# Up products of batch 0 in single matmuls between transposed scores, and its turns, gate and weightings one key tile earlier

## The chip, the cores and the metric

The kernel runs on 1 core of one Trainium2 chip. The metric is the device time of one execution in microseconds. Before the change the median of 3 runs is 396.58 us (395.40 to 396.65).

## The reference

Input x is 2 batches of 512 tokens of 128 numbers. Four blocks follow one another, each with a residual:

```
x = x + xattn0(layernorm(x), ctx)    # 16 heads of 64, masked, context of 154 tokens
x = x + moe0(layernorm(x))           # 8 experts (top 2) and a shared one, SiLU, hidden 128
x = x + xattn1(layernorm(x), ctx)    # 8 heads of 64
x = x + block(layernorm(x))          # self-attention and experts, below
# block(h):
  q, k, v = LN(h; g1, b1) @ Wq, Wk, Wv           # 16 heads of 8
  h = h + softmax(q k^T / sqrt(8)) v @ Wo
  t = LN(h; g2, b2)
  cw = softmax of the top 2 of t @ Wg, spread over 8 experts
  h + sum_e cw[e] * (relu(t @ W1[e]) @ W2[e])    # hidden 64 each
```

The change lies in the last block: the expert part of batch 0, which runs beside the last two units of the self-attention.

## The kernel before

The program is written out by hand as one instruction stream for each engine. Each stream runs in order, and semaphores join them. PE does matmuls and transposes, ACT exponentials and evictions, DVE reductions and elementwise work, POOL some small statistics, SP the DMAs of the stacks and of the output.

The self-attention has 8 units, (batch, group of 4 heads); units 0 to 3 are batch 0, units 4 to 7 batch 1. A unit has 4 key tiles kt. In each, PE writes four transposed score tiles j = 0 to 3, 128 keys by 512 queries (L788), ACT takes the exponential of each (L1093), and PE multiplies the exponentials of the key tile before with the values, in two halves of 8 matmuls (`values`, L730). In key tile 1 both halves of key tile 0's values come together (16 matmuls), with `back(u - 1)`, the transposes of the unit before (L748). Score maxima, which softmax subtracts, come from `score_pair` (PE, L717) and `pair_maxima` (DVE, L1468) up to a unit ahead; POOL splits them, PE turns them (`maxima`, L740), ACT copies them (L1069) and SP writes them into the stacks, on which the next unit's scores wait (`mrow_ready`).

PSUM has six areas. S0 and S1 have two banks each, T0, T1, C0 and C1 one each. `claim(ring, key)` gives PE the next area of a ring and makes it wait until the last reader of that area has freed it. The ring "W" (T0, T1, C1) takes the transposed scores, the ring "S" (S0, S1) takes score pairs, `back`, and before the change the up products, gate and weightings. C0 holds a unit's sum of values.

The experts of batch 0 are laid between units 6 and 7 by `ffn1_first(u, kt)`, called at the end of each key tile on PE, ACT and DVE, where u counts from unit 6:

- (0, 1): `xt(4, 0)`, four transposes of the normalised tokens `xh` (L328) and their eviction to `xT` on ACT (L853). DVE makes `xh` with `normalise(4, 0)` (L1153), at the end of unit 6's key tile 0.
- (0, 2): `gate(1, 0)`, eight small matmuls (L534), then logits on DVE; the exponential on ACT (L994) and the ranking on DVE (L1356 to L1384) are at (0, 3).
- (0, 3) and (1, 0): `up1(0, 0)` and `up1(0, 1)`, each two f32 matmuls of 512 columns (L552) into the two banks of an S area, and one ReLU of 128x1024 on ACT (L1007).
- (1, 1): `weight_rows(0)`, the turned top-2 weights (PE L591, ACT copy L1012).
- (1, 2) and (1, 3): `weights(0, e)`, four matmuls that spread the weights (L601), and on DVE the product with the hidden values (L1405).

After unit 7 come its `back`, the output projection of batch 1, the down products of batch 0 (`downs`, L612), and then the experts of batch 1, one step waiting on the other, to the end.

## Time and profile before

| | us |
|---|---|
| median of 3 runs | 396.58 |
| the profiled execution | 396.47 |
| its span | 394.7 |
| PE busy | 357.5 (91%) |
| DVE busy | 278.4 (71%) |
| ACT busy | 240.4 (61%) |

About 1.8 us of the execution lie outside the span. The mean granted clock of PE is 0.983 of full speed, and it is 1.00 from 280 us to the end. PE is the engine with the most work, but its share is an average over stages. In the stage of the change (about 340 to 366 us of the span) PE and ACT hand the W ring's three areas back and forth.

### The profile page before, as it was taken

The numbers are of one execution on the slowest core, as the hardware profiler recorded it, in microseconds if no ns is written. First come the engines' busy times: TensorE is split into PE (matmuls) and PEld (weight loads), VectorE is DVE, ScalarE is ACT, GpSimd is POOL, SyncE is SP. The second block draws the span as 40 slices with busy tenths as digits, with TensorE's granted clock in tenths as the row PEclk, the third lists the DMA queues.
The fourth block names the chain that finished last, engine by engine and source line by source line (L and its number), as shares of the span: only waits on it lengthen the run. The fifth ranks groups of instructions, "written<-read, shape, count | busy, mean of one in ns | idle before, by whom it ended". The sixth has DMA issues, their size and how long they took to land.

```text
span 394.7 us, 7668 instructions
## 1 busy us (share of the span) xinstructions
PE 357.5 (91%) x2761; PEld 227.7 (58%) x2761; DVE 278.4 (71%) x849; ACT 240.4 (61%) x697; POOL 52.4 (13%) x91
## 2 busy tenths in 40 slices
PE   6799999999999999897999889886889998898996
PEld 2366886778888666784778676232223343332644
DVE  2376988679888544886678777877899969741363
ACT  2356897767978556233667672144788888777130
POOL 3000480002000010021740202000000001100110
PEclk9999999999999999999599999998999999999999
DMA  7950000000000000000000029014230000000001
GB/s 167 279 129 1 2 2 1 2 2 1 2 2 1 2 0 2 0 2 0 3 0 2 0 84 226 14 41 151 51 83 2 3 1 2 2 1 2 0 27 28
DMA packets 15172, 13.03 MB, mean 33 GB/s; under 512 B 3040, under 2 KB 13503, under 8 KB 15135
## 3 DMA queue, kind: packets, MB, share of 16 engines
q1 hardware_dynamic: 14286, 11.51, 11.6%
q10 hardware_dynamic: 849, 1.04, 1.1%
q8 instruction: 22, 0.36, 0.4%
q14 instruction: 15, 0.12, 0.1%
HBM read 8.80 MB, written 3.67 MB: 32 GB/s over the span
## 4 chain that ended last, share of the span: by engine, by line
PE 62%; DVE 25%; ACT 7%; issue 3%; DMA 2%; POOL 0%; SPq 0%; DVEq 0%; ACTq 0%; POOLq 0%
PE pC L437 8%; PE pC L730 6%; DVE mx L1468 6%; PE pS L405 6%; PE pT L414 5%; ACT R L1093 4%; PE pT L390 3%; PE pS L543 3%; DVE prob L1239 3%; DVE x L1395 3%; PE pS L377 2%; PE pS L717 2%; PE pT L788 2%; PE pC L447 2%; DVE prob L1218 2%
## 5 line engine op out<-in xcount | busy, mean ns | idle before, releaser
L1468 DVE TENSOR_REDUCE mx<-pS 128x2 f32<-128x1024 f32 x64 | 74.4, 1217 | 10.5 <-PE pS L717 10.4
L911 ACT ACTIVATE prob<-prob,nm 128x154 f32<-128x154 f32 x128 | 52.6, 414 | 4.6 <-DVE nm L1218 4.6
L1093 ACT ACTIVATE R<-pT 128x512 f32<-128x512 f32 x84 | 47.6, 605 | 11.0 <-PE pT L788 10.0
L437 PE MATMUL pC<-space,turned 128*128 128x128 f32 x384 | 51.6, 278 | 0.0
L437 PEld LDWEIGHTS pC<-space,turned 128*128 128x128 f32 x384 | 47.6, 195 | 0.5 <-issue 0.5
L405 PE MATMUL pS<-space,R 64*128 64x154 f32 x384 | 39.3, 325 | 5.8 <-ACT prob L915 3.2
L924 ACT COPY turned<-pT 128x512 f32<-128x512 f32 x48 | 28.0, 584 | 26.3 <-PE pT L414 26.2
L1239 DVE TENSOR_TENSOR prob<-prob,rz 128x616 f32<-128x616 f32 x48 | 39.5, 823 | 1.6
L730 PE MATMUL pC<-R,space 128*32 128x256 f32 x512 | 39.9, 397 | 0.0
L405 PEld LDWEIGHTS pS<-space,R 64*128 64x128 f32 x384 | 28.5, 194 | 19.7 <-issue 12.9
L1218 DVE CUSTOM_DVE_ANT_0 prob<-pS,maskb 128x154 f32<-128x154 f32 x128 | 32.9, 313 | 8.5 <-PE pS L405 8.0
L414 PE MATMUL pT<-ident,prob 128*128 128x128 f32 x192 | 32.2, 292 | 4.5 <-DVE prob L1239 2.6
L717 PE MATMUL pS<-space 48*128 48x512 bf16 x128 | 25.1, 384 | 8.0 <-DVE mx L1468 7.9
L1093 ACT ACTIVATE R<-pC 128x512 f32<-128x512 f32 x44 | 26.6, 606 | 4.0 <-PE pC L788 3.5
L414 PEld LDWEIGHTS pT<-ident,prob 128*128 128x128 f32 x192 | 20.8, 144 | 13.5 <-issue 7.9
L788 PE MATMUL pT<-space 50*128 50x512 bf16 x84 | 25.7, 385 | 1.8 <-ACT R L1093 1.8
L915 ACT ACTIVATE prob<-pS,nm 128x154 f32<-128x154 f32 x64 | 24.1, 396 | 0.3 <-DVE nm L1228 0.2
L911 ACT ACTIVATION_READ_ACCUMULATOR prob<-prob,nm 128x1 f32 x128 | 24.2, 189 | 0.0
L717 PEld LDWEIGHTS pS<-space 48*128 48x128 bf16 x128 | 6.3, 93 | 27.9 <-DVE mx L1468 15.4
L1558 POOL TENSOR_SCALAR ve<-mv 128x4 f32<-128x4 f32 x8 | 1.8, 227 | 152.5 <-DVE mv L1145 80.2
L730 PEld LDWEIGHTS pC<-R,space 128*32 128x32 f32 x512 | 11.2, 109 | 16.0 <-issue 13.7
L788 PE MATMUL pC<-space 50*128 50x512 bf16 x44 | 16.8, 383 | 2.3 <-ACT R L1093 2.3
(225 smaller groups left out, 608.4 us busy)
## 6 DMA issues: line engine op xcount, KB each, us to landing
parts_scratch<-space SPq DMA_DIRECT2D x6, 256.0 KB, 2.2
space<-parts_scratch SPq DMA_DIRECT2D x8, 192.0 KB, 3.6
space<-parts_scratch SPq DMA_DIRECT2D x4, 288.0 KB, 5.6
parts_scratch<-space SPq DMA_DIRECT2D x2, 384.0 KB, 2.6
parts_scratch<-space SPq DMA_DIRECT2D x6, 128.0 KB, 2.2
x<-in_x_dram SPq DMA_DIRECT2D x2, 256.0 KB, 6.9
space<-in_L_xattn_Wq_dram ACTq DMA_DIRECT2D x2, 256.0 KB, 8.5
space<-in_L_xattn_Wo_dram SPq DMA_DIRECT2D x1, 512.0 KB, 10.4
```

Source lines behind the costliest of these rows:

```text
L405: last = mm(ps[:, 512 * i + T * j:512 * i + T * (j + 1)], a.QT[b][r, c, q * P:(q + 1) * P], a.KT[r, c, b, :], start=True, stop=True, skip_ ...
L414: last = tr(ps[:, j * P:(j + 1) * P], prob[:, k % PSLOTS, CHUNK[j]:CHUNK[j] + P], ident[:, :])
L437: last = mm(ps[:, 0:D], turned[:, k % 3, j * P:(j + 1) * P], a.VO[:, b, g, j, :], start=(g == 0 and j == 0), stop=False, skip_group_check= ...
L717: last = mm(ps[:, 512 * i:512 * i + 512], stackq[b][r, c, q * P:(q + 1) * P], stackk[b][r, c, :], start=True, stop=True)
L730: last = mm(pv[STRIP * j:STRIP * (j + 1), w], VS[b][:, kt, G4 * g + j, :], PT[:, 4 * kt + j, w], start=(kt == 0 and half == 0), stop=(kt = ...
L788: mm(ps[:, :], stackk[b][r, c, kt * P:(kt + 1) * P], stackq[b][r, c, :], start=True, stop=True).then_inc(full(("sst", u, kt, j)), 1)
L911: last = A.activation(p, p, ACT.Exp, bias=nm[:, k % 4, j:j + 1], scale=-1.0, accum_out=z[:, k % 4, j:j + 1])
L924: cp(turned[:, k % 3, :], ps[:, :]).then_inc(freed(("pt", n, t)), 1)
L1093: A.activation(PT[:, 4 * kt + j, :], ps[:, :], ACT.Exp, scale=SSCALE)\
L1218: last = V.tensor_tensor_reduce(prob[:, t % PSLOTS, j * TP:j * TP + T], ps[:, c:c + T], maskb[:, q, :], -1.0, LARGEST, ALU.add, ALU.min, n ...
L1239: tt(o, o, rz[:, k % 4, :].unsqueeze(2).broadcast_to([P, G4, T]), ALU.mult).then_inc(p_ready, 1)
L1468: V.tensor_reduce(mx[:, u % 2, k // 2, j:j + 2], ps[:, :].rearrange("p (i k) -> p i k", i=2), AX.X, ALU.max).then_inc(freed(("ss", u, k)), 1)
```

## The change

- PE: `up1(0, 0)` and `up1(0, 1)` give way to four single matmuls `up1_half(e, i)`, each into one area of the W ring, behind the second transposed score of a key tile (j == 1). In key tiles 0 and 1 of a unit they stand behind the values that may lie there, in key tiles 2 and 3 behind the first half of the values. They stand in unit 6's key tiles 2 and 3 and in unit 7's key tiles 0 and 1.
- ACT: each is evicted by its own ReLU of 128x512, behind the second exponential of that key tile.
- PE and ACT: `xt(4, 0)` moves to the end of unit 6's key tile 0, `gate(1, 0)` on PE to key tile 1, `weight_rows(0)` to unit 7's key tile 0, the two `weights` to key tiles 1 and 2. ACT's exponential of the gate moves from key tile 3 to 2.
- DVE: logits, gate and weightings move up one key tile in the same way; `normalise(4, 0)` stays where it was.

Lines of the changed kernel have other numbers; those that matter: L788 becomes L793, L717 L722, L730 L735, L748 L753, L328 L330, L534 L536, L591 L600, L601 L610. L562 is the single up product.

PE, unit 6's key tile 1 before, from its score pair to its end. `xh` are the normalised tokens, `prob` here the unit's sum of values, pT, pC and pS the PSUM areas:

```order
L717 MATMUL pS0<-space0 128x512 [waits S0_free]
L717 MATMUL pS0<-space0 128x512
L788 MATMUL pT1<-space0 128x512 [waits T1_free]
L788 MATMUL pC1<-space0 128x512 [waits C1_free]
L748 MATMUL pS1<-ident,prob 128x128 [waits S1_free,C0_free]
L748 MATMUL pS1<-ident,prob 128x128 x3
L730 MATMUL pC0<-R1,space0 32x256 [waits T1_free,C0_free]
L730 MATMUL pC0<-R1,space0 32x256 x7
L740 MATMUL pT0<-identb,mparts 8x128 [waits T0_free,mp_ready]
L740 MATMUL pT0<-identb,mparts 8x128 x3
L328 MATMUL pT1<-ident,xh 128x128 [waits T1_free,xh_ready]
L328 MATMUL pT1<-ident,xh 128x128 x3
```

The same engine with the change, from the end of unit 6's key tile 0 to key tile 1's `back`:

```order
L735 MATMUL pC0<-R1,space0 32x256 x4
L330 MATMUL pC1<-ident,xh 128x128 [waits C1_free,xh_ready]
L330 MATMUL pC1<-ident,xh 128x128 x3
L793 MATMUL pT0<-space0 128x512 [waits T0_free]
L793 MATMUL pT1<-space0 128x512 [waits T1_free]
L722 MATMUL pS0<-space0 128x512 [waits S0_free]
L722 MATMUL pS0<-space0 128x512
L793 MATMUL pC1<-space0 128x512 [waits C1_free]
L793 MATMUL pT0<-space0 128x512 [waits T0_free]
L753 MATMUL pS1<-ident,prob 128x128 [waits S1_free,C0_free]
L753 MATMUL pS1<-ident,prob 128x128 x3
```

The four transposes of `xh`, which before stood behind the maxima's transposes at the end of key tile 1, now stand ahead of all its scores, with their wait for `xh_ready`, and take C1, so that the third score waits for C1 too.

PE, unit 7's key tile 1 before, from its first score to its values:

```order
L788 MATMUL pC1<-space0 128x512 [waits C1_free]
L788 MATMUL pT0<-space0 128x512 [waits T0_free]
L788 MATMUL pT1<-space0 128x512 [waits T1_free]
L788 MATMUL pC1<-space0 128x512 [waits C1_free]
L748 MATMUL pS1<-ident,prob 128x128 [waits S1_free,C0_free]
L748 MATMUL pS1<-ident,prob 128x128 x3
L730 MATMUL pC0<-R1,space0 32x256 [waits T1_free,C0_free]
L730 MATMUL pC0<-R1,space0 32x256 x7
```

The same with the change, from the turned weights at the end of key tile 0:

```order
L600 MATMUL pC1<-identb,cparts 24x128 [waits C1_free,cparts_ready]
L600 MATMUL pC1<-identb,cparts 24x128 x3
L793 MATMUL pT0<-space0 128x512 [waits T0_free]
L793 MATMUL pT1<-space0 128x512 [waits T1_free]
L562 MATMUL pC1<-xT,W1 128x512 [waits C1_free]
L793 MATMUL pT0<-space0 128x512 [waits T0_free]
L793 MATMUL pT1<-space0 128x512 [waits T1_free]
L753 MATMUL pS1<-ident,prob 128x128 [waits S1_free,C0_free]
L753 MATMUL pS1<-ident,prob 128x128 x3
L735 MATMUL pC0<-R1,space0 32x256 [waits T1_free,C0_free]
L735 MATMUL pC0<-R1,space0 32x256 x7
```

The turned weights and the fourth up product both take C1, one behind the other, with two scores between. The turned weights came behind all of these rows before.

PE, the end of unit 7, before:

```order
L788 MATMUL pT1<-space0 128x512 [waits T1_free]
L788 MATMUL pC1<-space0 128x512 [waits C1_free]
L730 MATMUL pC0<-R1,space0 32x256 x4
L601 MATMUL pS1<-cT,Wk0 64x512 [waits S1_free,T0_free]
L601 MATMUL pS1<-cT,Wk0 64x512 x3
L730 MATMUL pC0<-R1,space0 32x256 [waits C1_free]
L730 MATMUL pC0<-R1,space0 32x256 x7
L748 MATMUL pS0<-ident,prob 128x128 [waits S0_free,C0_free]
```

And with the change:

```order
L793 MATMUL pT0<-space0 128x512 [waits T0_free]
L793 MATMUL pT1<-space0 128x512 [waits T1_free]
L735 MATMUL pC0<-R1,space0 32x256 [waits C1_free]
L735 MATMUL pC0<-R1,space0 32x256 x3
L793 MATMUL pC1<-space0 128x512 [waits C1_free]
L793 MATMUL pT0<-space0 128x512 [waits T0_free]
L735 MATMUL pC0<-R1,space0 32x256 x4
L735 MATMUL pC0<-R1,space0 32x256 [waits T0_free]
L735 MATMUL pC0<-R1,space0 32x256 x7
L753 MATMUL pS0<-ident,prob 128x128 [waits S0_free,C0_free]
```

The second weighting no longer stands between the last score and the last group of values; it is one key tile up.

```diff
--- before.py
+++ after.py
@@ -259,6 +259,8 @@
         units = [(b, g) for b in range(B) for g in range(HS // G4)]
         PAIRS = [[(2, 1)] * QT] + [[(1, 1)] * QT] * 3 + [[(1, 1), (1, 1), (1, 0), (1, 0)], [(1, 1)] * QT,
                                                          [(1, 0), (1, 0), (0, 0), (0, 0)], [(0, 0)] * QT]
+        UPS = {(len(units) - 2, 2): (0, 0), (len(units) - 2, 3): (0, 1),
+               (len(units) - 1, 0): (1, 0), (len(units) - 1, 1): (1, 1)}
         PARKS = (3, 4)
         TERM_ROWS = (((0, slice(0, 3)), (1, slice(3, 5)), (2, slice(5, 6))),
                      ((0, slice(0, 4, 3)), (0, slice(5, 6)), (1, slice(1, 5, 3)), (2, slice(2, 3))))
@@ -552,6 +554,13 @@
                     last = mm(ps[:, S * i:S * (i + 1)], w, xT[:, b, :], start=True, stop=True)
                 last.then_inc(full(("up", 1, b, e)), 1)
 
+            def up1_half(e, i):
+                if (e, i) == (0, 0):
+                    pe.wait_ge(W["W1"], 16)
+                ps = claim("W", ("up", 1, 0, e, i))
+                w = W1[:, 4 * e + 2 * i:4 * e + 2 * i + 2, :].rearrange("p e h -> p (e h)")
+                mm(ps[:, 0:S], w, xT[:, 0, :], start=True, stop=True).then_inc(full(("up", 1, 0, e, i)), 1)
+
             def bias_rows(b):
                 pe.wait_ge(comb_ready, b + 1)
                 ps = claim("K", ("combT", b))
@@ -657,18 +666,14 @@
 
             def ffn1_first(u, kt):
                 u -= len(units) - 2
+                if (u, kt) == (0, 0):
+                    xt(4, 0, "W")
                 if (u, kt) == (0, 1):
-                    xt(4, 0, "W")
-                if (u, kt) == (0, 2):
                     gate(1, 0, "S")
-                if (u, kt) == (0, 3):
-                    up1(0, 0)
                 if (u, kt) == (1, 0):
-                    up1(0, 1)
-                if (u, kt) == (1, 1):
                     weight_rows(0, "W")
-                if u == 1 and kt >= 2:
-                    weights(0, kt - 2)
+                if u == 1 and kt in (1, 2):
+                    weights(0, kt - 1)
 
             def ffn1_last():
                 xt(4, 1)
@@ -792,6 +797,8 @@
                                     score_pair()
                             if j % 2 and kt == 0 and u:
                                 values(u - 1, QT - 1, j // 2)
+                            if j == 1 and (u, kt) in UPS and kt < 2:
+                                up1_half(*UPS[u, kt])
                             if j == 3 and kt == 1:
                                 if u:
                                     back(u - 1)
@@ -800,6 +807,8 @@
                                     values(u, 0, half)
                             if j % 2 and kt >= 2:
                                 values(u, kt - 1, j // 2)
+                            if j == 1 and (u, kt) in UPS and kt >= 2:
+                                up1_half(*UPS[u, kt])
                         if kt == 1 and u + 1 < len(uu):
                             maxima(u + 1)
                         if u and g == 0 and kt == 2:
@@ -1007,6 +1016,11 @@
                 A.activation(hidden(1, b)[:, 2 * e:2 * e + 2, :].rearrange("p e s -> p (e s)"), ps[:, :],
                              ACT.Relu).then_inc(freed(("up", 1, b, e)), 1)
 
+            def up1_half(e, i):
+                ps = filled(act, ("up", 1, 0, e, i))
+                A.activation(hidden(1, 0)[:, 2 * e + i, :], ps[:, 0:S], ACT.Relu)\
+                    .then_inc(freed(("up", 1, 0, e, i)), 1)
+
             def weight_rows(b):
                 ps = filled(act, ("cT", 1, b))
                 cp(cT[:, b, :], ps[0:3 * E, 0:256].bitcast(BF16)).then_inc(freed(("cT", 1, b)), 1)
@@ -1042,14 +1056,11 @@
 
             def ffn1_first(u, kt):
                 u -= len(units) - 2
-                if (u, kt) == (0, 1):
+                if (u, kt) == (0, 0):
                     xt(4, 0)
-                if (u, kt) == (0, 3):
+                if (u, kt) == (0, 2):
                     gate(1, 0)
-                    up1(0, 0)
                 if (u, kt) == (1, 0):
-                    up1(0, 1)
-                if (u, kt) == (1, 1):
                     weight_rows(0)
 
             def ffn1_last():
@@ -1092,6 +1103,8 @@
                             ps = filled(act, ("sst", u, kt, j))
                             A.activation(PT[:, 4 * kt + j, :], ps[:, :], ACT.Exp, scale=SSCALE)\
                                 .then_inc(freed(("sst", u, kt, j)), 1)
+                            if j == 1 and (u, kt) in UPS:
+                                up1_half(*UPS[u, kt])
                         if kt == 0 and u:
                             back(u - 1)
                         if u == 0 and kt == 0:
@@ -1398,7 +1411,10 @@
 
             def weights(b, e):
                 ps = filled(dve, ("cb", 1, b, e))
-                if e == 0:
+                if b == 0:
+                    for i in range(2):
+                        taken(dve, ("up", 1, b, e, i))
+                elif e == 0:
                     taken(dve, ("up", 1, b, 1))
                     taken(dve, ("up", 1, b, 0))
                 h = hidden(1, b)[:, 2 * e:2 * e + 2, :].rearrange("p e s -> p (e s)")
@@ -1441,12 +1457,12 @@
 
             def ffn1_first(u, kt):
                 u -= len(units) - 2
+                if (u, kt) == (0, 1):
+                    logits(1, 0)
                 if (u, kt) == (0, 2):
-                    logits(1, 0)
-                if (u, kt) == (0, 3):
                     gate(1, 0)
-                if u == 1 and kt >= 2:
-                    weights(0, kt - 2)
+                if u == 1 and kt in (1, 2):
+                    weights(0, kt - 1)
 
             def ffn1_last():
                 logits(1, 1)
```

## Rows read from the trace of the kernel before

**Rows 1.** Page, part 4: the chain that ended last, by engine.

```profile
PE 62%; DVE 25%; ACT 7%; issue 3%; DMA 2%; POOL 0%; SPq 0%; DVEq 0%; ACTq 0%; POOLq 0%
```

**Rows 2.** Windows, key tiles: us, busy (instructions) per engine, clock, DMA.

```profile
339.80:344.17 4.37, 3.78 (x38) 1.85 (x35) 3.13 (x8) 3.56 (x8) 1.57 (x4) 1.00 0.00 0
344.17:347.47 3.30, 3.30 (x29) 1.65 (x29) 0.00 (x0) 2.82 (x6) 0.26 (x1) 1.00 0.03 7
347.47:351.41 3.94, 3.94 (x25) 1.27 (x25) 1.65 (x12) 2.17 (x5) 0.00 (x0) 1.00 0.00 0
351.41:355.88 4.47, 4.08 (x25) 1.27 (x24) 2.82 (x17) 3.46 (x6) 0.00 (x0) 1.00 0.00 0
355.88:359.66 3.78, 2.71 (x29) 1.34 (x28) 0.55 (x2) 2.98 (x5) 0.00 (x0) 1.00 0.00 0
359.66:362.32 2.66, 2.66 (x26) 0.73 (x24) 0.00 (x0) 2.50 (x5) 0.00 (x0) 1.00 0.03 6
362.32:364.93 2.61, 2.61 (x27) 0.74 (x25) 1.22 (x1) 2.06 (x4) 0.00 (x0) 1.00 0.00 0
```

**Rows 3.** Timeline, units 5 to 6: start us, us, engine, line, operation, names, count.

```profile
336.75 3.48 DVE L1468 TENSOR_REDUCE mx<-pS 128x2 f32<-128x1024 f32 x3
...
339.24 0.64 PE L730 MATMUL pC<-R,space 128*32 128x256 f32 x8
...
340.15 1.11 DVE L1153 TENSOR_SCALAR xh<-space,mv,rstd 128x128 f32<-128x128 f32 x4
...
343.58 0.66 PE L328 MATMUL pT<-ident,xh 128*128 128x128 f32 x4
...
344.28 0.78 ACT L853 ACTIVATE xT<-pT,cols 128x512 f32<-128x512 f32 x1
```

**Rows 4.** Timeline, unit 7, key tile 3: its first half.

```profile
362.32 0.39 PE L788 MATMUL pC<-space 50*128 50x512 bf16 x1
...
362.64 0.64 PE L730 MATMUL pC<-R,space 128*32 128x256 f32 x8
...
362.81 0.60 ACT L1093 ACTIVATE R<-pC 128x512 f32<-128x512 f32 x1 [0.53 <-PE pC L788]
...
363.30 1.08 ACT L1093 ACTIVATE R<-pT 128x512 f32<-128x512 f32 x2
```

**Rows 5.** Timeline: the first pair of up products and its eviction.

```profile
349.49 0.30 PEld L552 LDWEIGHTS pS<-xT,W 128*128 128x128 f32 x2 [0.41 <-issue]
...
350.03 1.45 PE L552 MATMUL pS<-xT,W 128*128 128x512 f32 x3
...
351.41 0.09 PEld L788 LDWEIGHTS pT<-space 50*128 50x128 bf16 x1 [0.76 <-issue]
...
351.51 1.02 ACT L1007 ACTIVATE space<-pS 128x1024 f32<-128x1024 f32 x1 [1.39 <-PE pS L552]
```

**Rows 6.** Timeline: a single 512-column f32 product, and what follows.

```profile
199.25 1.02 PE L390 MATMUL pT<-xT,space 128*128 128x512 f32 x2
200.20 0.79 PE L405 MATMUL pS<-space,R 64*128 64x154 f32 x8
```

**Rows 7.** Timeline: the gate of batch 0 on PE and ACT.

```profile
346.48 1.06 PE L534 MATMUL pS<-Wg,xT 128*128 128x8 f32 x8
...
349.88 0.25 ACT L994 ACTIVATE ex<-ex 128x32 f32<-128x32 f32 x1
```

**Rows 8.** Timeline: the end of unit 7.

```profile
364.25 0.62 ACT L1093 ACTIVATE R<-pC 128x512 f32<-128x512 f32 x1
...
364.35 0.62 PE L601 MATMUL pS<-cT,Wk 24*64 24x512 bf16 x4
...
364.93 1.07 PE L730 MATMUL pC<-R,space 128*32 128x256 f32 x16
```

**Rows 9.** Windows around the longest stall of PE.

```profile
186.00:188.00 2.00, 0.00 (x0) 0.00 (x0) 0.92 (x5) 1.99 (x10) 1.26 (x2) 0.75 0.00 0
188.00:190.00 2.00, 1.92 (x11) 1.61 (x12) 1.90 (x6) 1.51 (x9) 0.00 (x0) 0.50 0.00 0
```

## Prediction

> **What bounds it now.** I read the chain of waits first. PE holds 62% of it, DVE 25%, ACT 7% [rows 1], issue and DMA the rest. That is an average, so the next view is the windows of the key tiles which the change touches, 339.80 to 364.93 us [rows 2]. There PE is busy in nearly all of each window, but not in 339.80 to 344.17 (3.78 of 4.37), 351.41 to 355.88 (4.08 of 4.47) and 355.88 to 359.66 (2.71 of 3.78). ACT has 2.06 to 3.56 us of work in each. So neither engine bounds this stretch alone: PE's scores wait for areas that ACT still reads, and ACT waits for scores. DVE matters at one place, the start: three reductions of maxima run from 336.75 for 3.48 us, and right behind them comes `xh`, 340.15 to 341.26 [rows 3].
>
> The bare price of a key tile comes from the timeline [rows 4]. Scores at 362.32, values at 362.64: two scores take PE 0.32. Eight values from 362.64 with 0.64 busy let the next start 0.07 before their recorded end, 0.57. A half key tile is 0.89, a key tile 1.78. ACT starts 0.49 behind a score (362.81), the next exponential 0.49 later (363.30), each 0.60 long, so an area is free 0.60 after its exponential starts. Four exponentials take 1.95, more than PE's 1.78: without extras ACT sets the pace, with an up product in the key tile PE does.
>
> **The change part by part.** The arithmetic is the same. PE's f32 products of 512 columns stay four, ACT's elements too, the gate, turned weights and weightings are moved and not changed. No DMA is added or moved; the stacks of unit 7 hang on the maxima, which come some 2 us later (below) and have the rest of unit 6 as cover.
>
> First term, the transposes of `xh`. PE is through unit 6's key tile 0 at 339.24 + 0.57 = 339.81 [rows 3]. With the change the next thing in its queue are the transposes that need `xh`, ready at 341.26. PE waits 1.45 us, and behind it are queued all scores of key tile 1, the score pair that DVE wants next, and `back` of unit 5. DVE can't be earlier, since it goes without a gap from one reduction to the next and nothing before this place moves. Before, the same transposes stood at 343.58, 2.3 us after `xh` was there, and waited for nothing. ACT takes its copy 0.70 behind PE's start and needs 0.78 [rows 3]: 342.0 to 342.8. It has nothing else, as it has no scores. The third score waits for C1 until 342.8 (0.3), the fourth for T0 until the first exponential, now 342.7 to 343.3 (another 0.3). Then come `back` (0.59, as the like four transposes of 343.58 to the window's end 344.17), sixteen values (1.0 of the 1.07 in [rows 8]), the maxima (0.2, an estimate which cancels, since both kernels have them) and the gate (0.99: 346.48 [rows 7] to the window's end 347.47 [rows 2]). Key tile 2 starts at 346.4. Before it was 344.17, with the gate still to come: 345.16 on the same footing. The change is 1.3 us behind here. The gate's answer is asked for at 346.5 rather than 347.5, but ACT comes to its exponential only behind key tile 2's, about 349.9, the very time it had before (349.88 [rows 7]); so the ranking on DVE ends when it ended before, ahead of the turned weights' new place.
>
> Second term, the halves. The pair takes PE from 349.49 to 351.41 [rows 5], 1.92 us, 0.96 for each. A single product bracketed by other work took 0.95 (199.25 to 200.20 [rows 6]), but its weights had been loaded under the work before. The load in [rows 5] was not, it comes after 0.41 of no issue, and the next load after 0.76. Each product is two passes; three passes were 1.45 us busy [rows 5], two 1.02 [rows 6], so one is 0.43. Four are 1.72, so a pair has 0.2 of entry and exit. I take 2 x 0.43 + 0.2 = 1.06 for a half. Four halves are 4.24 against 3.84 for two pairs, 0.4 more; the bounds are 0 (at 0.95) and 0.4. The Trainium skill, TensorE: Matmul & The Clock Gate, section Architectural detail, says that PE can pull weight loads ahead of matmuls in flight. By that rule entry costs nothing, a half is 0.95, and the sum would be 1.1 instead of 1.5. The trace disagrees at this line, where the load follows a gap of 0.41.
>
> On ACT a ReLU of 1024 took 1.02 [rows 5], one of 512 counts like an exponential, 0.49 from start to start, so two cost 0.98. That is even.
>
> Third term, what the halves remove. Before, ACT had to sit out 1.39 us for a pair [rows 5]. With halves the wait shrinks to some 0.6, and PE's key tile 2 goes through without a stall: 1.78 + 1.06 = 2.84, start of key tile 3 at 349.2. In key tile 3 the first values need key tile 2's last exponential, about 350.1 (ACT has now five evictions and the gate in line): 0.5 of waits, unit 7 starts at 352.6. Key tile 0 is the same, 3.3, and with the turned weights 356.2. Before, key tile 1 started at 355.88 with both pairs done but without the turned weights. In key tile 1 the fourth half claims C1, which holds the turned weights; ACT copies those behind the fourth exponential and the copy of unit 6's sum, until 357.7. PE waits 0.9 for that, and its two scores 0.6 before, though overlapping. With half, scores, `back`, values and the first weighting (0.58: 364.35 to 364.93 [rows 8]) key tile 2 starts at 361.2; before it was 359.66 + 0.58 = 360.24 with the weighting counted in. That is 1.0 behind. Key tile 2 with the second weighting ends at 363.8; before, 362.32 + 0.58 = 362.90: 0.9 behind.
>
> Fourth term, the end of unit 7. Before, the second weighting (0.58) lay exactly in PE's wait for the last exponential: that ends 364.25 + 0.62 = 364.87, the values start at 364.93 [rows 8]. Moved up, it costs its 0.58 there, and the wait is bare here: scores, values, scores and then 0.49 + 0.49 + 0.60 of ACT until 366.4. So 1.5 behind, 0.6 of it from this term.
>
> From here on everything is one chain (sum of values, its transposes, projection, statistics, experts of batch 1), and the whole shift arrives at the end.
>
> The sum: +1.3 (the wait, net of what comes back at once) - 0.8 (waits shortened up to key tile 3 of unit 7) + 0.4 (entry and exit) + 0.6 (bare end) = 1.5, or 1.1 with halves at 0.95. I take 1.3, the middle, since the waits are laid out in full. The profiled execution took 396.47 and the median is 396.58, so 396.5 + 1.3 = 397.8 us.
>
> **Rivals.**
> The finer grain gives back more than the wait costs (faster). Before, the stages' bare work, with pairs at 1.92 and the other prices above, is 20.7 us against 25.13, 4.5 us of waits, of which 3.4 lie behind key tile 1 of unit 6. If halves took them away, what is left is +1.3 + 0.4 - 3.4 = -1.7: 394.8 us. For it speaks the 1.39 of ACT and PE's idle 1.07 in 355.88 to 359.66 [rows 2]. Against it, C1 is claimed behind the turned weights' copy in that same key tile, and ACT's 1.95 a key tile bounds key tiles 2 and 3 of unit 7. It decides if key tile 1 of unit 7 takes under 3.7 us with its half.
>
> A wash. The wait at `xh` is there but half of the rest comes back: +1.3 - 1.3 = 0: 396.5 us. For it, PE's queue could hide entry and exit, and ACT may be in step with the halves. Against, the bare end.
>
> The clock. After PE's longest stall the granted clock was 0.75 and then 0.50, the lower level, 1.2 GHz [rows 9]. Here PE would be idle 1.45 us soon after a shorter wait for DVE. If that brings the lower level for some 3 us of PE work, it costs an estimated 1.5 to 3 more: 399.9. Against it, the clock stayed at 1.00 in 355.88 to 359.66 with 1.07 idle [rows 2].
>
> **How the numbers follow.** A measurement can tell about 0.3% from no change, 1.2 us. Forecast (+0.6 to +2.0) 0.62, its own range 397.1 to 398.5; a little over half of it, 0.36, lies above +1.2. Faster 0.13, a wash 0.14, the clock 0.11. Slower: 0.36 + 0.11 = 0.47. Faster: 0.12. Same: 0.41. The range reaches into the faster case and the clock's: 395.4 to 399.3.
>
> **What would show it.** PE idle by about 1.4 us ahead of the transposes of `xh` at 340 to 341, released by DVE. The fourth up product (unit 7, key tile 1) held up by ACT's copy of the turned weights. Singles of about 1.06 from first load to next load. The last sixteen values at 366.0 to 366.4 with idle ahead of them, released by ACT. The rest of the profile like before, shifted. I am wrong if PE comes to unit 7's key tile 2 before 360.2, or if `xh` is ready by the time PE wants it.

## The result, and the profile after

The changed kernel takes 400.59 us (median of 8 runs, 397.26 to 405.62) against 396.36 us for the kernel before (8 runs, 393.57 to 399.06): ratio 1.0106, 95% interval 1.0065 to 1.0147. It is slower, by more than the range of the prediction allowed. Two later comparisons of the same kernel gave 1.0068 and 1.0025 (below), so the first one shows it at its worst. The ratios leave out executions more than 1.5% above the fastest of their kernel; medians, means and counts take in all of them.

The profiled execution of the changed kernel took 399.45 us, span 397.6. The chain that ended last has the same shares as in [rows 1], by one hundredth:

```profile
PE 61%; DVE 25%; ACT 8%; issue 3%; DMA 1%; POOL 0%; ACTq 0%; DVEq 0%; POOLq 0%
```

So the average says nothing, and the stretch of the change has to be read. The timeline of the changed kernel, with the columns of [rows 3], begins where `xh` is made:

```profile
340.68 0.64 PE L735 MATMUL pC<-R,space 128*32 128x256 f32 x8
...
341.60 1.11 DVE L1166 TENSOR_SCALAR xh<-space,mv,rstd 128x128 f32<-128x128 f32 x4
342.76 0.66 PE L330 MATMUL pC<-ident,xh 128*128 128x128 f32 x4 [1.44 <-DVE xh L1166]
...
343.45 0.78 ACT L862 ACTIVATE xT<-pC,cols 128x512 f32<-128x512 f32 x1 [1.10 <-PE pC L330]
344.28 0.39 PE L793 MATMUL pC<-space 50*128 50x512 bf16 x1 [0.33 <-ACT xT L862]
...
346.88 1.06 PE L536 MATMUL pS<-Wg,xT 128*128 128x8 f32 x8
...
348.75 0.30 PEld L562 LDWEIGHTS pT<-xT,W 128*128 128x128 f32 x2 [0.41 <-issue]
348.76 1.12 PE L562 MATMUL pT<-xT,W 128*128 128x512 f32 x2
...
349.81 0.09 PEld L793 LDWEIGHTS pC<-space 50*128 50x128 bf16 x1 [0.76 <-issue]
...
349.92 0.60 ACT L1021 ACTIVATE space<-pT 128x512 f32<-128x512 f32 x1 [0.48 <-PE pT L562]
...
358.55 0.58 ACT L1026 COPY cT<-pC 24x512 bf16<-24x512 bf16 x1
...
359.19 1.13 PE L562 MATMUL pC<-xT,W 128*128 128x512 f32 x2 [0.53 <-ACT cT L1026]
...
367.87 1.07 PE L735 MATMUL pC<-R,space 128*32 128x256 f32 x16 [0.51 <-ACT R L1104]
```

First read the start of `xh`: 341.60, where [rows 3] have 340.15. Nothing is changed up to here, so 1.45 us of the difference between these two profiled executions came from upstream. It was already there, and more, at DVE's first query eviction, at 14.51 us in the kernel before and at 16.99 in the changed one, in code that is the same in both:

```profile
14.51 0.69 DVE L1187 TENSOR_SCALAR R<-pT 128x512 f32<-128x512 f32 x1 [1.35 <-PE pT L390]
```

```profile
16.99 0.69 DVE L1200 TENSOR_SCALAR R<-pT 128x512 f32<-128x512 f32 x1 [1.56 <-PE pT L392]
```

PE works at the lower clock at first. In the kernel before, its two context products at 7.45 us take 0.79 us, in the changed one, at 7.72 us, they take 1.39. Over the 20 profiles of all kernels here the granted clock becomes full at 5.9 to 6.7 us of the span in 8 and at 10.8 to 15.4 in 12. The kernel before and the changed one, word for word, are both in either group (6.1 and 14.7 us, 6.3 and 15.4). So it goes with the execution and is no effect of the change.

Then read the rest against `xh`. The last sixteen values of unit 7 start at 367.87, before at 364.93 [rows 8]: 2.94 later, of which 2.94 - 1.45 = 1.49 arose in the stretch. PE's wait at the transposes is 1.44, the single product lasts from its load at 348.75 to the next load at 349.81, 1.06, the fourth single is released by the copy of the turned weights, and the last values wait 0.51 for ACT, bare. The windows of the changed kernel, key tile by key tile (columns of [rows 2]):

```profile
341.25:347.87 6.62, 4.75 (x47) 2.81 (x44) 3.23 (x8) 4.40 (x9) 1.83 (x4) 1.00 0.01 2
347.87:350.71 2.84, 2.84 (x24) 0.81 (x23) 0.57 (x3) 1.88 (x4) 0.00 (x0) 1.00 0.01 3
350.71:354.06 3.35, 3.25 (x26) 0.88 (x22) 2.08 (x15) 2.65 (x7) 0.00 (x0) 1.00 0.00 0
354.06:357.78 3.72, 3.60 (x30) 1.13 (x27) 1.81 (x10) 2.92 (x7) 0.00 (x0) 1.00 0.00 0
357.78:362.70 4.92, 4.29 (x30) 1.55 (x32) 0.55 (x2) 3.90 (x8) 0.00 (x0) 1.00 0.02 3
362.70:365.27 2.57, 2.57 (x26) 0.73 (x25) 1.22 (x1) 2.06 (x4) 0.00 (x0) 1.00 0.00 0
365.27:367.87 2.60, 2.09 (x22) 0.59 (x20) 1.22 (x1) 2.06 (x4) 0.00 (x0) 1.00 0.00 0
```

PE idles in the first window (6.62 - 4.75 = 1.87 us), is full with the first single (2.84 of 2.84), and loses 0.63 in unit 7's key tile 1. The clock is 1.00 throughout in this execution. From the last sixteen values to the end of the span both profiles have 29.7 to 29.8 us. So the schedule accounts for 1.5 us, and the first measurement has 4.2. The experiments had two questions: is the 1.5 made as the prediction said, and where is the rest?

### The profile page after: what moved, and what is told of

Same layout as the page of the kernel before. It is cut to its first block, busy times and chain, and to the rows that moved or that the text cites. A ratio compares the mean times of both kernels' runs of the same rounds, so it can differ in the third digit from the quotient of the medians.

```text
span 397.6 us, 7671 instructions
## 1 busy us (share of the span) xinstructions
PE 361.0 (91%) x2761; PEld 227.9 (57%) x2761; DVE 278.5 (70%) x849; ACT 240.8 (61%) x699; POOL 52.4 (13%) x91
## 4 chain that ended last, share of the span: by engine, by line
PE 61%; DVE 25%; ACT 8%; issue 3%; DMA 1%; POOL 0%; ACTq 0%; DVEq 0%; POOLq 0%
PE pC L439 8%; DVE mx L1484 7%; PE pC L735 6%; PE pS L407 6%; PE pT L416 5%; ACT R L1104 4%; PE pT L392 3%; PE pS L545 3%; DVE prob L1252 3%; DVE x L1408 3%; PE pS L379 2%; PE pT L366 2%; PE pS L722 2%; PE pC L449 2%; DVE prob L1231 2%
## 5 line engine op out<-in xcount | busy, mean ns | idle before, releaser
L1104 ACT ACTIVATE R<-pT 128x512 f32<-128x512 f32 x87 | 49.4, 604 | 11.3 <-PE pT L793 10.3
L735 PE MATMUL pC<-R,space 128*32 128x256 f32 x512 | 39.9, 397 | 0.7 <-ACT R L1104 0.5
L722 PE MATMUL pS<-space 48*128 48x512 bf16 x128 | 25.6, 394 | 7.6 <-DVE mx L1484 7.5
L1104 ACT ACTIVATE R<-pC 128x512 f32<-128x512 f32 x41 | 24.8, 604 | 5.3 <-PE pC L793 4.8
L793 PE MATMUL pT<-space 50*128 50x512 bf16 x87 | 26.3, 395 | 1.7 <-ACT R L1104 1.4
L722 PEld LDWEIGHTS pS<-space 48*128 48x128 bf16 x128 | 6.3, 94 | 28.1 <-DVE mx L1484 15.3
L735 PEld LDWEIGHTS pC<-R,space 128*32 128x32 f32 x512 | 11.2, 109 | 17.2 <-issue 13.4
L1010 ACT ACTIVATE R<-pS,cols 128x512 f32<-128x512 f32 x18 | 11.4, 685 | 11.1 <-PE pS L545 11.1
```

Source lines behind the costliest of these rows:

```text
L722: last = mm(ps[:, 512 * i:512 * i + 512], stackq[b][r, c, q * P:(q + 1) * P], stackk[b][r, c, :], start=True, stop=True)
L735: last = mm(pv[STRIP * j:STRIP * (j + 1), w], VS[b][:, kt, G4 * g + j, :], PT[:, 4 * kt + j, w], start=(kt == 0 and half == 0), stop=(kt = ...
L793: mm(ps[:, :], stackk[b][r, c, kt * P:(kt + 1) * P], stackq[b][r, c, :], start=True, stop=True).then_inc(full(("sst", u, kt, j)), 1)
L1104: A.activation(PT[:, 4 * kt + j, :], ps[:, :], ACT.Exp, scale=SSCALE)\
```

## The experiments

Below, "the stretch" is the time from unit 5's `back` in key tile 1 (PE's transposes of its sum, L753 at 331.57 in the changed kernel) to the last sixteen values of unit 7. It holds every edit and nothing of the start, and is 34.80 us before and 36.30 with the change. PE is busy for 31.84 of it before and for 32.17 with the change, so of the 1.50 us 1.17 are more idle time of PE (2.96 and 4.13) and 0.33 more work. Each measurement has a ratio to the kernel before, with its 95% interval.

**The changed kernel again.** No edit, twice.

> The changed kernel, word for word, once more beside the other three. Theory A (the key tiles' schedule alone): the changed stretch is 1.5 us longer, as the profile has it (last sixteen values 2.9 us later than before, of which 1.45 us are there already when xh is made), so the median is 1.5 us above before, ratio 1.004, and the rest of the 4.2 us seen at first is scatter between executions. Theory B (the clock): PE's idle time ahead of the transposes of xh puts the clock on its lower level in many executions that were not profiled, so the ratio is again about 1.010 and the mean granted clocks of its runs lie lower than those of before.

> The changed kernel word for word for the third time. Theory A: stretch 36.30 us as twice before, its ratio to before lies around 1.004 and scatters by 0.3%; low clock only upstream of the change and at the very end. Theory B (the change itself makes the clock worse): ratio 1.007 to 1.011 once more and none of its executions reaches a mean clock of 0.987 or more, which about a fifth of those of the kernel before have.

Measured 399.56 us, 1.0068 (1.0026 to 1.0111), and 399.30 us, 1.0025 (0.9991 to 1.0059). The stretch was 36.29 and 36.30. Over the three comparisons, 32 executions, the mean is 2.35 us above that of the 187 executions of the kernel before in the later comparisons, its copies counted (standard error 0.42, 95% interval 1.5 to 3.2). The schedule's 1.5 us lie at the lower end of that, and as much again at its upper end. The ratio of the third comparison, 1.0025, is nearer to theory A, but none of its executions reached a mean clock of 0.987, as theory B had it.

**The kernel before against itself.** No edit, twice.

> The kernel before, word for word, in the place of a changed one. Theory A (what the first comparison had above 1.5 us is scatter of start and clock, not the change): its ratio to before differs from 1 by up to 0.3%, and its executions fall into the same groups of time and granted clock. If a theory held that the changed kernel makes the states upstream of the change worse, this one would sit at 1.000 and the changed kernel's executions would have groups of their own.

> The kernel before word for word as a kernel of its own, again. Theory A: ratio 1.000 within 0.4%, stretch 34.80. It shows beside the changed kernel how far apart like kernels are measured.

Measured 1.0024 (0.9983 to 1.0065) and 1.0003 (0.9967 to 1.0040), stretch 34.81 and 34.79. So the stretch repeats to 0.02 us where the clock is full, while two sets of executions of one kernel can stand 0.24% apart. The stretch is the finer instrument of the two, as long as the loss is one of the schedule.

**One part alone.** Singles only: the kernel before with `up1_half` in its four places, turns, gate and weightings left. Moves only: all moves, while the up products stay pairs in S areas (`up1`) at the end of a key tile. Against the kernel before, shortened to the edits of PE that matter:

```diff
# singles only
-                if (u, kt) == (0, 3):
-                    up1(0, 0)
-                if (u, kt) == (1, 0):
-                    up1(0, 1)
+                            if j == 1 and (u, kt) in UPS and kt >= 2:
+                                up1_half(*UPS[u, kt])
# moves only, PE
-                if (u, kt) == (0, 1):
+                if (u, kt) == (0, 0):
                     xt(4, 0, "W")
-                if (u, kt) == (0, 2):
+                if (u, kt) == (0, 1):
                     gate(1, 0, "S")
-                if u == 1 and kt >= 2:
-                    weights(0, kt - 2)
+                if u == 1 and kt in (1, 2):
+                    weights(0, kt - 1)
```

> Only the single up products (unit 6 key tiles 2, 3 and unit 7 key tiles 0, 1), with the transposes of xh, gate, turned weights and weightings where they were before the change. Theory A: no wait at xh and no bare end, 0.4 us for entry and exit of four products against about 0.8 us of shorter waits: the last sixteen values 0 to 1 us earlier than before, counted from xh. If the single products were what costs, it would be 1 us or more later. Theory B: no clock effect, ratio 0.997 to 1.002.

> Only the single up products, word for word as before: the version with the shortest stretch so far (33.90 us against 34.80). Theory A: the stretch is 33.90 again and the time 0.9 us under before, ratio 0.998, which a measurement with a scatter of 0.4% may not tell from 1.

> Only the moves by one key tile; the up products stay pairs in S areas at the end of unit 6's key tile 3 and unit 7's key tile 0. Theory A: the wait of 1.4 us at xh and the bare end are there, the long waits of ACT for a pair too: the last sixteen values 1.5 to 2.5 us later than before, counted from xh, ratio 1.004 to 1.006. Theory B: also the clock's extra, ratio 1.010 or more.

Singles only: 396.26 us, 0.9999 (0.9957 to 1.0041), and again 396.89, 0.9969 (0.9931 to 1.0008); stretch 33.90 and 33.89, so 0.90 us shorter than before. Moves only: 401.00 us, 1.0099 (1.0060 to 1.0137), stretch 36.53, 1.73 longer; its ratio is nearer to theory B's 1.010 than to theory A's. The two parts pull in opposite directions. Before, PE waited twice for an area while ACT was behind with an up product:

```profile
353.08 0.39 PE L788 MATMUL pT<-space 50*128 50x512 bf16 x1 [0.39 <-ACT R L1093]
...
357.56 0.39 PE L788 MATMUL pC<-space 50*128 50x512 bf16 x1 [1.07 <-ACT R L1093]
```

With singles only, PE's waits between 338.5 us and the last sixteen values are two, none at a single:

```profile
340.55 0.39 PE L723 MATMUL pS<-space 48*128 48x512 bf16 x2 [0.90 <-DVE mx L1485]
...
343.99 0.39 PE L794 MATMUL pC<-space 50*128 50x512 bf16 x1 [0.59 <-ACT R L1105]
...
357.72 1.12 PE L563 MATMUL pT<-xT,W 128*128 128x512 f32 x2
```

The waits of 0.39 and 1.07 are gone. PE idles 1.72 us of the stretch instead of 2.96 and is busy 32.18 instead of 31.84: 1.24 less and 0.34 more make the 0.90. The fourth single (357.72) claims an area that no copy of the turned weights holds, and runs at once. Together the parts make 1.50 where their sum is 1.73 - 0.90 = 0.83: in the full change the singles give back less than alone.

**The wait for `xh`.** DVE normalises ahead, in unit 5's key tile 1, and the transposes stay at their new place.

```diff
# DVE
+                        if u == len(uu) - 3 and kt == 1:
+                            normalise(4, 0)
-                        if u == len(uu) - 2 and kt == 0:
-                            normalise(4, 0)
```

> The changed kernel with DVE's normalisation that makes xh put a unit earlier, into unit 5's key tile 1 right behind the division there, where DVE was idle for 0.72 us. Measure: the stretch from unit 5's transposes of its predecessor (its back, in key tile 1) to the last sixteen values of unit 7, which is 34.80 us before and 36.30 us with the change. Theory A (the wait for xh is the cost of the moves): PE's wait of 1.44 us goes, DVE is 0.3 to 1.0 us later with its reductions, stretch 35.2 to 35.9 us. If the stretch stays at 36.3, the wait only stood in for another one, DVE's or ACT's.

Measured 397.47 us, 1.0003 (0.9962 to 1.0044), stretch 35.31: 0.99 shorter than with the change, not the whole 1.44. The third score of that key tile now waits 0.55 for ACT's copy of `xT` instead of 0.33; where the rest goes no run takes apart. The transposes follow the values without a wait:

```profile
340.08 0.64 PE L735 MATMUL pC<-R,space 128*32 128x256 f32 x8
340.65 0.66 PE L330 MATMUL pC<-ident,xh 128*128 128x128 f32 x4
```

**The late steps.** First the two weightings alone go back to unit 7's key tiles 2 and 3, then the turned weights too.

```diff
# PE; DVE or ACT in the same way
-                if u == 1 and kt in (1, 2):
-                    weights(0, kt - 1)
+                if u == 1 and kt >= 2:
+                    weights(0, kt - 2)
# in the second kernel also
-                if (u, kt) == (1, 0):
+                if (u, kt) == (1, 1):
                     weight_rows(0, "W")
```

> The changed kernel with only the two weightings put back, to the ends of unit 7's key tiles 2 and 3. Theory A: the second of them lies in PE's wait for the last exponential again, so the bare end of 0.5 us goes: the same stretch is 35.7 us instead of 36.3 (0.6 us less). If it stays within 0.2 us of 36.3, the end was not what cost.

> The changed kernel with turned weights and weightings put back to unit 7's key tiles 1, 2 and 3; only the transposes of xh and the gate stay moved. In the run with the weightings alone put back the stretch (unit 5's back to the last sixteen values) was 35.74 us, with the single products alone 33.90. Theory A: the fourth up product no longer waits for C1 behind the copy of the turned weights, which takes 0.4 to 0.9 us off, stretch 34.8 to 35.4, and the rest up to 33.90 is the wait at xh. If the conflict at C1 costs nothing, it stays at 35.7.

Weightings back: 399.98 us, 1.0037 (0.9994 to 1.0081), stretch 35.74, 0.56 shorter. Both back: 399.25 us, 1.0071 (1.0037 to 1.0105), stretch 35.54, another 0.20, where 34.8 to 35.4 was expected. Compared with singles only, this last kernel has only the transposes of `xh` and the gate moved up: these cost 35.54 - 33.90 = 1.64. Early `xh` gave back 0.99 of that kind, so some 0.65 goes with the place of the two steps, and no run shows it apart. With the weightings back, the second one covers the last exponential again:

```profile
368.66 0.62 PE L610 MATMUL pS<-cT,Wk 24*64 24x512 bf16 x4
369.24 1.07 PE L735 MATMUL pC<-R,space 128*32 128x256 f32 x16
```

**Singles one key tile earlier.** An attempt at a better version: early `xh`, transposes and gate one key tile up as in the change, singles in unit 6's key tiles 1 to 3 and unit 7's key tile 0, turned weights and weightings where they were.

```diff
# shortened: the places of the singles
-        UPS = {(len(units) - 2, 2): (0, 0), (len(units) - 2, 3): (0, 1),
-               (len(units) - 1, 0): (1, 0), (len(units) - 1, 1): (1, 1)}
+        UPS = {(len(units) - 2, 1): (0, 0), (len(units) - 2, 2): (0, 1),
+               (len(units) - 2, 3): (1, 0), (len(units) - 1, 0): (1, 1)}
```

> A version meant to beat both: xh as in the run before this one, its transposes at the end of unit 6's key tile 0, the four single up products in unit 6's key tiles 1, 2, 3 and unit 7's key tile 0, turned weights and weightings where they were before the change. Theory A: no wait at xh, no product waiting for C1 behind the turned weights' copy, the end covered: stretch 33.0 to 34.2 us against 34.80 before and 33.90 with the single products alone; time 0.5 to 1.8 us under before.

A miss: 398.80 us, 1.0047 (1.0007 to 1.0088), stretch 34.69 instead of 33.0 to 34.2. The first single now waits for its own input, `xT` from ACT, and a score waits in unit 7's key tile 1, which has no up product left to cover its exponentials:

```profile
343.72 1.10 PE L563 MATMUL pC<-xT,W 128*128 128x512 f32 x2 [0.64 <-ACT xT L863]
...
359.23 0.39 PE L794 MATMUL pT<-space 50*128 50x512 bf16 x1 [0.59 <-ACT R L1105]
```

**Work in the wait for `xh`.** Six bf16 matmuls of 512 columns ahead of the transposes; what they write is overwritten.

```diff
                 if (u, kt) == (0, 0):
+                    warm("W", 6)
                     xt(4, 0, "W")
```

> Six bf16 matmuls of 512 columns, whose result is overwritten, go ahead of the transposes of xh into the area that these take, so PE has 1.3 us of work in its 1.44 us of idle time. Theory A: nothing on the path changes, same time as the changed kernel within 0.2 us. Theory B: the clock stays up, the median falls 2 to 3 us below the changed kernel and the mean granted clocks rise.

Measured 399.42 us, 1.0055 (1.0010 to 1.0100), stretch 36.30. Its interval overlaps that of every repeat of the change: by itself this settled nothing. Upstream, where all kernels are alike, the clock falls near two longer waits of PE, in each of the 14 profiles of kernels without work in those waits (from 187 to 192 us, and from 265 to 274), and hides what the wait for `xh` does.

**The two upstream waits filled.** So the next kernels keep PE busy there: 18 instead of 4 overwritten matmuls at the start of the second cross attention, and 9 ahead of the second score pair in unit 0's key tile 1. Below, a wait is called filled when PE has such matmuls in it.

```diff
-                warm("T", 4)
+                warm("T", 18)
-                                for _ in range(PAIRS[u][kt][0]):
+                                for n in range(PAIRS[u][kt][0]):
+                                    if (u, kt, n) == (0, 1, 1):
+                                        warm("W", 9)
```

> The kernel before, with 14 more matmuls of 512 bf16 columns, whose result is overwritten, in PE's wait of 3.2 us at the start of the second cross attention, and 9 in its wait of 2.15 us in the first unit of the self-attention. Both waits precede the stretches of low clock. If those waits are what lowers the clock, the profile has no low stretch between 20 us and the end, the mean clock is 0.99 or more in most executions, and the median falls 2 to 4 us below before. If not, nothing changes.

> The changed kernel with the same matmuls in the same two waits. Theory A (the change costs its schedule alone): 1.5 us above before_kept, mean clocks the same as there. Theory B (the wait for xh brings a low stretch in some executions): 2.5 to 4 us above before_kept, mean clocks lower by 0.004 to 0.009 in many executions, and a good chance that the profile has a low stretch behind 341 us.

> The changed kernel with work in the two upstream waits, as after_kept, and with six matmuls of 512 bf16 columns in PE's wait for xh. Theory B (the wait for xh lowers the clock in some executions): mean clocks like those of before_kept (a third at 1.000, lowest 0.986), no executions at 0.975, median 1.5 us above before_kept's 394.9, so 396.4, and 2 us or more below after_kept. Theory A (the clock doesn't care for this wait): the same times and clocks as after_kept.

> The changed kernel with work in the two upstream waits only, word for word as after_kept. Theory B: again a quarter or more of its executions lie at a mean clock of 0.980 or less, and median 3 to 4 us above before_kept's 394.9. Theory A: clocks as in filled_kept.

Kernel before, filled: 394.90 us, 0.9949 (0.9907 to 0.9990), stretch 34.80. Changed kernel, filled: 398.81 us, 1.0005 (0.9957 to 1.0052), and again 398.09 us, 1.0044 (1.0005 to 1.0082), stretch 36.30 in the latter's profile. With the wait for `xh` filled too: 396.33 us, 1.0003 (0.9972 to 1.0034), stretch 36.30. Here the long executions count too, so medians and counts of all of them are what to compare.

The profiled execution of the first of the two changed, filled kernels is one of the longer ones, 401.47 us, and it shows a low clock behind the wait for `xh`. Its windows:

```profile
338.00:339.80 1.80, 1.19 (x18) 0.25 (x10) 1.80 (x4) 1.14 (x3) 0.00 (x0) 1.00 0.04 9
339.80:341.00 1.20, 0.37 (x3) 0.38 (x4) 0.77 (x4) 0.42 (x1) 0.00 (x0) 1.00 0.00 0
341.00:343.00 2.00, 1.67 (x9) 0.36 (x7) 1.13 (x1) 1.68 (x4) 0.00 (x0) 0.71 0.00 0
343.00:345.00 2.00, 2.00 (x13) 1.11 (x16) 0.64 (x3) 1.04 (x3) 1.70 (x4) 0.50 0.00 0
...
343.00:352.00 9.00, 9.00 (x47) 4.49 (x46) 1.21 (x6) 2.74 (x7) 1.84 (x4) 0.50 0.00 1
352.00:354.00 2.00, 1.90 (x20) 0.50 (x18) 0.28 (x3) 2.00 (x5) 0.00 (x0) 0.98 0.00 0
```

and its timeline:

```profile
337.34 0.39 PE L722 MATMUL pS<-space 48*128 48x512 bf16 x2 [0.90 <-DVE mx L1486]
...
340.63 0.55 PE L330 MATMUL pC<-ident,xh 128*128 128x128 f32 x3 [1.44 <-DVE xh L1168]
...
344.22 1.94 PE L735 MATMUL pC<-R,space 128*32 128x256 f32 x16
...
369.92 1.07 PE L735 MATMUL pC<-R,space 128*32 128x256 f32 x16 [0.51 <-ACT R L1106]
```

PE waits 0.90 for DVE before 337.34, 1.44 for `xh` before 340.63, and the clock falls to 0.50, which is 1.2 GHz: the sixteen values that took 1.07 take 1.94. By the windows (0.71 over 2 us, 0.50 over 9, 0.98 over 2) the low clock lasts 10.2 us, from 341.8 to 352.1; it begins 1.2 us after PE has its work again. The stretch between `back` at 329.44 and the last values at 369.92 is 40.48, 4.2 more than the schedule's 36.30. In the kernel with the wait filled, the same place reads:

```profile
336.22 1.47 PE L320 MATMUL pC<-identb 128*128 128x512 bf16 x6
337.73 0.66 PE L330 MATMUL pC<-ident,xh 128*128 128x128 f32 x4
```

```profile
336.00:338.00 2.00, 1.97 (x17) 0.78 (x9) 1.67 (x5) 1.32 (x3) 0.00 (x0) 1.00 0.00 0
...
340.00:342.00 2.00, 2.00 (x27) 1.28 (x26) 0.74 (x3) 1.20 (x4) 1.60 (x4) 1.00 0.00 0
```

The mean clock of each execution tells how often. All four kernels have the upstream waits filled:

| | executions | mean clock below 0.983 | mean us |
|---|---|---|---|
| kernel before | 12 | 0 | 395.35 |
| changed, `xh` wait bare | 24 | 6 | 399.1 |
| changed, `xh` wait filled | 12 | 0 | 396.48 |
| singles only | 24 | 0 | 394.6 |

Filling the wait takes off 2.6 us (standard error 0.77, 95% interval 1.1 to 4.1), at the same schedule. The kernel with the wait filled was measured beside the second of the two sets with it bare, and against that set alone the difference of means is 2.3 us. In that set 2 of 12 executions lie at 0.980 or less, in the first 4 of 12; a quarter or more was expected. 6 of 24 against 0 of 12 could by itself be chance (7 in 100, if executions are independent), against 0 of 48 in the other three kernels together it hardly could (1 in 1000).

The kernels with no such wait aren't at the full clock in each execution either. Both profiled executions of the singles-only kernel in the table have a mean clock of 0.987 and three low stretches of 3.4 us, at 168, 195 and 226 us, all ahead of the change, and 1.00 through it (the first of the two):

```profile
330.00:370.00 40.00, 36.46 (x323) 13.55 (x321) 22.95 (x60) 30.31 (x59) 3.70 (x9) 1.00 0.01 1
```

A mean clock below 0.983 needs more than that, an estimated 13 us or more at the lower level (2 x 0.017 x 395), which is why the table counts there.

With the wait filled, the changed and the former kernel differ by 396.48 - 395.35 = 1.1 in means and 396.33 - 394.90 = 1.4 in medians, what the schedule says. With the wait bare the medians differ by 3.9 and 3.2.

**Singles and filled waits together.** Singles only, with the two upstream waits filled: the edits of those two experiments together.

> The single up products alone, with the same matmuls in the two waits: 0.9 us below before_kept in both theories, 3 to 5 us below before, the fastest so far.

> The single up products alone with work in the two upstream waits, word for word as halves_kept, which was 1.7 us below before. Both theories: about 395 us, ratio 0.993 to before, stretch 33.90 us.

Measured 395.18 us, 0.9935 (0.9893 to 0.9978), and 393.59 us, 0.9930 (0.9891 to 0.9969), stretch 33.90 both times. Both intervals lie below 1. The first expectation, 0.9 us below the filled kernel before and 3 to 5 below the one before, was missed: 395.18 is 0.3 above the one and 1.7 below the other. Most of the gain is the filling, 0.9949 by itself; the singles' share, 0.9 us by the stretch, doesn't stand out in the total (-0.7 us between the means of those 24 executions and the filled kernel before, standard error 0.94).

## Why the prediction was wrong

For the schedule it was right. Shifted by the 1.45 us that came from upstream, its positions meet the trace:

| start of | forecast + 1.45 | measured |
|---|---|---|
| unit 6, key tile 2 | 347.85 | 347.87 |
| unit 6, key tile 3 | 350.65 | 350.71 |
| unit 7, key tile 0 | 354.05 | 354.07 |
| unit 7, key tile 1 | 357.65 | 357.78 |
| unit 7, key tile 2 | 362.65 | 362.70 |
| unit 7, key tile 3 | 365.25 | 365.27 |
| last sixteen values | 367.85 | 367.87 |

- *The wait for `xh`, +1.3 net.* Right: PE idles 1.44, key tile 2 stands where forecast. Removing the wait gives back 0.99 (early `xh`); the rest goes with the place of the moved steps and is not shown apart.
- *Entry and exit of the singles, +0.4.* Right in size: 1.06 each, four times in the trace, with PE's weight loads idle for 0.41 ahead of its own load and for 0.76 ahead of the next. The Trainium skill, TensorE: Matmul & The Clock Gate, section Architectural detail, says that PE can pull a weight load ahead of matmuls in flight. At this line the trace doesn't show it: load and product start together, at 348.75 and 348.76.
- *Waits shortened, -0.8.* Right as a net figure, but it was explained first by ACT's wait for a pair, and ACT's waits hardly shrink: 0.48, 0.70, 0.80 and 0.24 for the four singles, 2.22 together, where the two pairs cost 1.39 [rows 5] and 1.01, 2.40 together. What goes are PE's own waits for areas, 0.39 and 1.07. PE's wait for the copy of the turned weights was put at 0.9. The row of the single has 0.53, counted from the recorded end of the score before; counted from start to start, as the prediction does (0.16 for a score), it is 359.19 - 358.27 - 0.16 = 0.76. Moves only has that wait too, 0.93 at a score. The copy's place costs 0.20 (the two late-step kernels), so it is one part of why the singles give back less here than alone.
- *The bare end, +0.6.* Right: 0.56 by the kernel with the weightings put back, and 0.51 of PE idle ahead of the last values.
- *The sum.* The terms gave 1.5 and the stretch 1.50. I took 1.3, the middle between 1.5 and 1.1, against the reading of my own row. That was off by 0.2.
- *The rival of finer grain.* Wrong for this kernel and right for a part of it: alone, the singles do take 0.90 out. With the 0.4 for entry and exit that is 1.3 of waits, where this rival had 3.4; PE's recorded idle time behind key tile 1 of unit 6 was only 1.46 in the kernel before (17.46 - 16.00 from 347.47 to 364.93).
- *The rival of the clock.* Here the prediction failed: its sum has no term for the clock behind the wait that the change makes. It set this case aside, at 0.11, because the clock stayed at 1.00 through 1.07 us of idle elsewhere [rows 2], and it treated clock and schedule as two cases of which one holds. The runs show both at once: the schedule's 1.5 in every execution, and the clock in some. At the wait for `xh` it fell in the profile shown, 4.2 us dearer, and of 24 executions with the upstream waits filled 6 had a mean clock below 0.983, none with this wait filled. Its 0.90 us wait for DVE shortly ahead, which stood in the profile, was named only as "a shorter wait".

What this explains of the size: 1.5 us from the schedule. The mean over the three comparisons is 2.35 with an error of 0.42, so 0.85 are left for the clock in the changed kernel as it is. Its mean clock over the same 32 executions is 0.9790 against 0.9818 for the kernel before, and 0.0028 of 398 us is 1.1 us of full clock lost, an estimate of the same size. With the upstream waits filled the clock's share was 2.6, with an error of 0.77. The first comparison's 4.2 lies 1.9 above the mean of the three; copies of the kernel before that differ by up to 0.24% show that a part of such a figure is chance.

That the clock falls at this wait in the changed kernel without the upstream filling is not shown by a profile: in the six taken of kernels with this wait bare and nothing filled, the low stretches lie upstream. What speaks for it are the mean clocks. Over the 68 executions of those kernels they average 0.9785 (standard error 0.0006), over the 60 of the changed forms without the bare wait 0.9809 (0.0006), over the 187 of the kernel before 0.9818 (0.0004). The highest values say less: of the 68 none reached 0.986, where 40 of the 187 did and 3 of the 12 with the wait filled, but of the 12 with early `xh`, which have no such wait, none did either. How often the clock falls there stays open, and so does why it becomes full at 6 us of the span in some executions and at 11 to 15 in others.

## What to carry to other kernels

A step moved up past the moment when its input is ready turns slack into a wait at the head of an in-order queue: before such a move, find its input's ready time in the trace, and leave a late filler (here the second weighting) where it covers a wait. Price a new wait of PE twice, for its length and for the clock that may fall behind it, and take the second from many executions and not from one profile. Long products split between scores pay off if the area they claim isn't held by a slow eviction; test such a part alone, since a bundle of edits can hide a gain.

## What the hardware did that was not expected

The largest gain was in no part of the change. In the kernel before, PE waits 3.21 us for ACT up to 188.08 and 2.15 us for DVE up to 268.51. Its clock is low for 10.2 us from 187.0, that is from 2.1 us into the first wait, and for 3.4 us from 268.9, 0.4 us after the second one has ended (the first two windows are in [rows 9]):

```profile
188.08 1.40 PE L405 MATMUL pS<-space,R 64*128 64x154 f32 x8 [3.21 <-ACT prob L915]
...
268.51 0.39 PE L717 MATMUL pS<-space 48*128 48x512 bf16 x2 [2.15 <-DVE mx L1468]
```

```profile
196.00:198.00 2.00, 2.00 (x15) 1.61 (x14) 0.47 (x1) 0.58 (x1) 1.94 (x2) 0.69 0.04 8
...
267.00:269.00 2.00, 0.49 (x4) 0.12 (x4) 2.00 (x3) 0.44 (x1) 0.00 (x0) 0.98 0.98 322
269.00:271.00 2.00, 2.00 (x20) 0.85 (x19) 1.71 (x2) 1.09 (x2) 0.61 (x3) 0.50 0.74 248
271.00:273.00 2.00, 2.00 (x16) 0.52 (x10) 0.21 (x1) 0.57 (x1) 0.00 (x0) 0.67 0.04 8
```

With matmuls whose results nobody reads in those waits, at full clock, the profiled execution has no low stretch before its end and a span of 390.6 us instead of 394.7:

```profile
183.14 4.06 PE L318 MATMUL pT<-identb 128*128 128x512 bf16 x18
187.39 0.79 PE L405 MATMUL pS<-space,R 64*128 64x154 f32 x8 [0.20 <-ACT prob L917]
...
263.21 2.12 PE L318 MATMUL pT<-identb 128*128 128x512 bf16 x9
```

The same eight products take 0.79 instead of 1.40 us there. Not each execution of the filled kernel is at the full clock: the mean clocks of its 12 lie between 0.986 and 1.000. And the falls aren't the same in each execution of one instruction stream: in the two profiles of the changed kernel with the upstream waits filled, PE waits 1.44 us for `xh` in both, and the clock fell behind it in one and held in the other.
